# Gated cross-attention with a routed feed-forward: a ring of eight, spare places for weights, and a new order behind the attention

**Trace summary.** How to read it: one execution, slowest core, us unless ns; L and a number is a source line. 1 busy time by engine, 2 the same in 40 slices (tenths; PEclk the granted TensorE clock), 3 DMA queues, 4 the chain that set the end, 5 groups by cost and what they waited for, 6 DMA issues and landing times.

```text
span 552.7 us, 10423 instructions
## 1 busy us (share of the span) xinstructions
PE 501.2 (91%) x3388; PEld 328.2 (59%) x3389; DVE 416.3 (75%) x1471; ACT 358.4 (65%) x349; POOL 121.8 (22%) x96
## 2 busy tenths in 40 slices
PE   7896869677999988999999999898899999999993
PEld 5441313103444553555565554797899999999992
DVE  4899997889986799995789895675666666666630
ACT  1899999999999999999999997420111111111110
POOL 2000000060021071021265121344222222222222
PEclk9799999779999989999999999999999999999998
DMA  4103940045523046143384523479766666666541
GB/s 136 40 0 113 423 160 1 0 158 193 163 78 95 2 159 201 49 133 98 87 226 123 173 97 106 119 219 255 206 181 189 188 182 188 189 187 188 178 106 19
DMA packets 32832, 77.48 MB, mean 140 GB/s; under 512 B 4471, under 2 KB 25591, under 8 KB 26647
## 3 DMA queue, kind: packets, MB, share of 16 engines
q1 hardware_dynamic: 24848, 67.22, 35.8%
q0 software_dynamic: 7344, 9.72, 9.5%
q10 hardware_dynamic: 599, 0.02, 0.1%
HBM read 60.65 MB, written 16.29 MB: 139 GB/s over the span
## 4 chain that ended last, share of the span: by engine, by line
PE 53%; ACT 29%; DVE 9%; DMA 3%; issue 2%; SPq 1%; POOL 0%; POOLq 0%
PE h_ps L718 20%; ACT hbuf L571 19%; PE y_bank L730 19%; PE rho L683 10%; ACT hbuf L577 8%; DVE hbuf L889 5%; PE misc L663 3%; DMA w_st<-in_w 1%; ACT hgT L600 1%; PE xsT_bank L672 1%; DMA hgT<-in_x 1%; DVE stats L856 1%; DMA out<-y_sb,meta 1%; SPq L374 1%; SPq L375 1%
## 5 line engine op out<-in xcount | busy, mean ns | idle before, releaser
L571 ACT ACTIVATE hbuf<-hbuf 128x2048 f32<-128x2048 f32 (+3 forms) x160 | 231.5, 1500 | 12.6 <-DVE hbuf L889 12.6
L889 DVE TENSOR_SCALAR hbuf<-featT,txtb 128x512 f32<-128x512 f32 x490 | 202.8, 480 | 25.4 <-PE rho L683 24.3
L683 PE MATMUL rho<-hbuf,wpad 128*32 128x512 f32 x1232 | 165.8, 622 | 28.3 <-ACT hbuf L577 17.9
L718 PEld LDWEIGHTS h_ps<-xsT,w_st 128*128 128x128 f32 x1280 | 150.2, 193 | 31.2 <-issue 29.1
L718 PE MATMUL h_ps<-xsT,w_st 128*128 128x128 f32 x1280 | 156.0, 279 | 5.9 <-issue 3.0
L730 PE MATMUL y_bank<-w_sb,hgT 128*128 x640 | 149.0, 383 | 1.9 <-DVE y_sb L1071 1.7
L600 ACT ACTIVATE hgT<-h_ps 128x1024 f32<-128x1024 f32 x40 | 40.8, 1020 | 154.8 <-PE h_ps L718 154.7
L515 POOL DMA_INDIRECT out<-y_sb,meta x40 | 76.9, 1924 | 282.7 <-DVE y_sb L1071 146.7
L730 PEld LDWEIGHTS y_bank<-w_sb,hgT 128*128 128x128 f32 x640 | 117.4, 190 | 31.4 <-issue 17.6
L683 PEld LDWEIGHTS rho<-hbuf,wpad 128*32 128x32 f32 x1232 | 30.1, 110 | 116.1 <-ACT hbuf L577 45.5
L1055 DVE STREAM_TRANSPOSE xsT<-xs 32x64 f32<-32x64 f32 x352 | 83.0, 236 | 8.0 <-DMA xs<-row_scratch 3.5
(11 more groups left out here) (132 smaller groups left out, 188.2 us busy)
## 6 DMA issues: line engine op xcount, KB each, us to landing
w_st<-in_w SPq DMA_DIRECT2D x40, 1024.0 KB, 4.9
w_sb<-in_w SPq DMA_DIRECT2D x8, 1024.0 KB, 13.2
xs<-row_scratch SPq DMA_DIRECT2D x40, 132.5 KB, 4.5
row_scratch<-pad SPq DMA_DIRECT2D x33, 132.5 KB, 19.9
x_res<-in_x SPq DMA_DIRECT2D x4, 512.0 KB, 5.8
out<-x_res SPq DMA_DIRECT2D x4, 512.0 KB, 3.8
hgT<-in_x SPq DMA_DIRECT2D x3, 512.0 KB, 4.0
out<-y_sb,meta POOLq DMA_INDIRECT x40, 6.1
```

What stands on the lines that cost most here:

```text
L571: ins = s.activation(h, h, ACT.Tanh)
L683: ins = t.matmul(rho[q % 2][32 * j:32 * j + 32, :], wpad[:, c, 31 - r:63 - r], hbuf[:, k % HB, j, :], start=(k == 0), stop=(last and c == ...
L718: ins = t.matmul(h_ps[:, k * P:(k + 1) * P], w1_st[:, par, c, k * P:(k + 1) * P], xsT[:, par, c, :], start=(c == 0), stop=(c == DC - 1))
L889: ins = v.tensor_scalar(hbuf[:, k % HB, j:j + 1, :], featT[:, c, q:q + 1, :], txtb[:, c, bb, CG * r + j:CG * r + j + 1], None, ALU.add)
```

**Starting point.**

| what | before |
| --- | --- |
| median of 3 runs | 553.99 us |
| span of the profiled execution | 552.7 us |
| TensorE matmul busy | 501.2 us (91%) |
| VectorE busy | 416.3 us (75%) |
| ScalarE busy | 358.4 us (65%) |
| GpSimd busy | 121.8 us (22%) |
| moved by DMA | 77.48 MB, mean 140 GB/s |

**Task.**

```python
h   = tanh(txt_proj[:, None] + feat_proj[:, :, None] + b)     # b, 1024, 77, 256
rho = einsum('bftd,d->bft', h, w[:, 0]) + (1 - qm)[:, None] * NEG
att = softmax(rho, axis=-1)
txt_h = einsum('bft,btd->bfd', att, textual_features)
x = x + tanh(g_xattn) * (tanh(txt_h @ Wcw.T + bcw) * features + tanh(txt_h @ Wcb.T + bcb))
# second half, on the layer norm of x
probs = softmax(x @ router_w.T); vals, idx = top_k(probs, 2)
for e in range(8):
    out += sum(where(idx == e, vals, 0))[:, None] * (gelu(x @ w1[e].T) @ w2[e].T)
x = x + tanh(g_ffn) * out
```

**Modification.**

`HB` goes from 4 to 8. The steps that rank the experts and build the table become generators; inside a quarter one step of them is taken after each text sum of VectorE, from block 8 on, instead of in one piece at blocks 11 and 13. TensorE turns a quarter's scores behind the next quarter's first score block, not ahead of it. The w1 of tiles 16, 17 and 18 is loaded into buffers 0 to 2 of the ring, each as soon as its last score block is done. The rows of tiles 18 and 19 are turned by TensorE and copied, no longer turned by VectorE's 32x32 transposes. The lists of places now reach to 180, so that the tiles 13 to 18 and the last quarter's settling are placed by them too, in another order. The entries shown for one quarter stand for quarters 1 to 3, and `TURNED` is 20. The cut diff:

```diff
-HB = 4
+HB = 8
+SPARE = 3
+class Tie:
+    def __init__(self, eng, sem):
+        self.eng, self.sem, self.n = eng, sem, 0
+    def __call__(self, ins):
+        self.n += 1
+        ins.then_inc(self.sem, 1)
+        yield
+        self.eng.wait_ge(self.sem, self.n)
...
-        PE_S = {4: "count"}
-        ACT_S = [{}, {(1, 2): "exp", (3, 0): "tanh", (5, 2): "exp_router"},
-                 {(2, 1): "exp", (4, 0): "tanh", (6, 1): "exp_router"},
-                 {(2, 1): "exp", (4, 0): "tanh", (6, 1): "exp_router"}]
-        DVE_S = {3: ("scores_out",), 4: ("mask",), 5: ("gates",), 6: ("affine",), 7: ("scale", "top2", "x2"),
-                 8: ("place",), 11: ("ranks",), 13: ("table",), 22: ("x1",)}
+        PE_S = [{}, {0: ("turn_scores",), 4: ("count",)},
...
+                 {2: ("turn_scores",), 8: ("count",)}]
+        ACT_S = [{}, {(2, 0): "exp", (4, 0): "tanh", (6, 0): "exp_router"},
...
+                 {(0, 0): "exp", (6, 0): "tanh", (10, 0): "exp_router"}]
+        DVE_S = [{}, {3: ("scores_out",), 4: ("mask",), 5: ("gates",), 6: ("affine",),
+                  7: ("scale", "top2", "x2"), 8: ("place", "ranks", "table"), 22: ("x1",)},
...
+                 {0: ("scores_out",), 1: ("mask",), 2: ("gates", "affine", "scale", "top2", "x2"),
+                  4: ("place", "ranks"), 10: ("table", "x1")}]
-        UP2 = (..., 149, 159)
+        UP = (..., 148, 153, 163, 166, 170, 172, 175)
+        UP2 = (..., 149, 153, 164, 167, 170, 174, 176)
+        TURN = (..., 145, 151, 160, 162, 168, 168, 174, 178)
+        DOWN = (..., 142, 150, 161, 164, 169, 171, 174, 175)
+        DOWN2 = (..., 144, 151, 162, 165, 169, 171, 174, 178)
+        GELU = (..., 148, 154, 157, 168, 172, 177, 177, 179)
-        XOUT = (..., 141, 149, 156)
+        XOUT = (..., 141, 149, 155, 160, 160, 162, 169, 174, 176, 178)
+        YOUT = (..., 144, 152, 155, 160, 163, 166, 171, 174, 176)
+        END = 180
+        def w1_at(i):
+            if isinstance(i, int) and SURE - SPARE <= i < SURE:
+                return hbuf[:, i - SURE + SPARE].rearrange("p (c u) m -> p c (u m)", c=DC)
+            return w1_st[:, i % 2]
...
             def w1_load(i, par):
                 e = sp.value_load(tab_e[0:1, bass.ds(i, 1)], min_val=0, max_val=E - 1)
-                if not (isinstance(i, int) and i < 2):
+                if isinstance(i, int) and SURE - SPARE <= i < SURE:
+                    sp.wait_ge(h_used, NBLK * NQ - HB + i - SURE + SPARE + 1)
+                    sp.dma_start(w1_at(i), w1[:, bass.ds(e, 1)]...).then_inc(spare_in[i - SURE + SPARE], 16)
+                    return
+                if isinstance(i, int) and i in (SURE, SURE + 1):
+                    sp.wait_ge(hg_ok, SURE - SPARE)
+                elif not (isinstance(i, int) and i < 2):
                     sp.wait_ge(hg_ok, i - 1)
...
-            rows_of(16, 17)
+            rows_of(16)
             weights_of(15)
+            rows_of(17)
+            weights_of(16, 17)
             rows_of(18)
-            weights_of(16, 17)
+            weights_of(18)
             pads(3)
-            weights_of(18)
-            sp.wait_ge(table_ok, NQ)
-            weights_of(SURE)
+            sp.wait_ge(table_ok, 3 + 1)
+            weights_of(19)
             settled(3)
-            rows_of(SURE)
-            rows_of(SURE + 1)
+            weights_of(20)
+            rows_of(19, 20, 21)
             x1_store(3)
...
                 for j in range(summed(q, k)[1]):
                     ins = v.tensor_scalar(hbuf[:, k % HB, j:j + 1, :], ...)
-                ins.then_inc(sum_ok, 1)
+                    if j == summed(q, k)[1] - 1:
+                        ins.then_inc(sum_ok, 1)
+                    if waiting and next(waiting[0], "done") == "done":
+                        waiting.pop(0)
...
-                tlink(v.tensor_tensor(left[:], cum[:, 0, :], worked[:], ALU.subtract))
+                yield from tie(v.tensor_tensor(left[:], cum[:, 0, :], worked[:], ALU.subtract))
...
-            x_out(18, 2, 5)
-            x_out(19, 3, 5)
+                        x_out(i, i % 4, None if i < TURNED else i // 4 + 1)
```

More of the change, by code:

```diff
@@ L77, with all_of @@
 P_LINKS = 1
+SPARE = 3
 def in_register(eng, value):
     return value if isinstance(value, int) else eng.to_reg(value)
+class Tie:
[6 more added lines that the diff above has]
+        self.eng.wait_ge(self.sem, self.n)
+def all_of(steps):
+    for _ in steps:
+        pass
 class Link:
@@ L268, in flamingo_moe @@
         w1_in = [sem("w1_in0"), sem("w1_in1")]
+        spare_in = [sem("spare_in" + str(n)) for n in range(SPARE)]
         xsT_ps_ok = sem("xsT_ps_ok")
@@ L306, in flamingo_moe @@
[L306 to L309, removed]
-        LAST = NQ * NBLK
+        PE_P = {0: (0, "route"), 1: (1, "turn"), 4: (1, "project0"), 6: (1, "project1"), 7: (1, "route"),
+            14: (2, "turn"), 17: (2, "project0"), 19: (2, "project1"), 20: (2, "route"),
+            27: (3, "turn"), 30: (3, "project0"), 32: (3, "project1"), 33: (3, "route")}
@@ new lines, in flamingo_moe @@
+        DVE_P = {0: (1, "stats"), 3: (1, "norm"), 6: (1, "turned"), 9: (1, "projected0"),
+            11: (1, "projected1"), 13: (2, "stats"), 16: (2, "norm"), 19: (2, "turned"),
+            22: (2, "projected0"), 24: (2, "projected1"), 26: (3, "stats"),
+            29: (3, "norm"), 32: (3, "turned"), 35: (3, "projected0"),
+            37: (3, "projected1"), 38: (3, "routed")}
+        LAST = NQ * NBLK
+        PE_S = [{},
+                 {0: ("turn_scores",), 4: ("count",)},
+                 {0: ("turn_scores",), 4: ("count",)},
+                 {0: ("turn_scores",), 4: ("count",)},
+                 {2: ("turn_scores",), 8: ("count",)}]
@@ new lines, in flamingo_moe @@
+        ACT_S = [{},
+                 {(2, 0): "exp", (4, 0): "tanh", (6, 0): "exp_router"},
+                 {(2, 0): "exp", (4, 0): "tanh", (6, 0): "exp_router"},
+                 {(2, 0): "exp", (4, 0): "tanh", (6, 0): "exp_router"},
+                 {(0, 0): "exp", (6, 0): "tanh", (10, 0): "exp_router"}]
+        DVE_S = [{},
+                 {3: ("scores_out",), 4: ("mask",), 5: ("gates",), 6: ("affine",),
+                  7: ("scale", "top2", "x2"), 8: ("place", "ranks", "table"),
+                  22: ("x1",)},
+                 {3: ("scores_out",), 4: ("mask",), 5: ("gates",), 6: ("affine",),
+                  7: ("scale", "top2", "x2"), 8: ("place", "ranks", "table"),
+                  22: ("x1",)},
+                 {3: ("scores_out",), 4: ("mask",), 5: ("gates",), 6: ("affine",),
+                  7: ("scale", "top2", "x2"), 8: ("place", "ranks", "table"),
+                  22: ("x1",)},
+                 {0: ("scores_out",), 1: ("mask",), 2: ("gates", "affine", "scale", "top2", "x2"),
+                  4: ("place", "ranks"), 10: ("table", "x1")}]
@@ new lines, in flamingo_moe @@
+        UP = (56, 65, 71, 81, 87, 102, 105, 116, 121, 126, 133, 140, 148, 153, 163, 166, 170, 172,
+            175)
+        UP2 = (57, 67, 73, 84, 90, 103, 108, 119, 123, 129, 134, 140, 149, 153, 164, 167, 170, 174,
+            176)
+        TURN = (55, 58, 67, 74, 84, 94, 103, 109, 119, 125, 130, 134, 145, 151, 160, 162, 168, 168,
+            174, 178)
+        DOWN = (60, 71, 81, 88, 97, 110, 119, 124, 127, 136, 142, 150, 161, 164, 169, 171, 174, 175)
+        DOWN2 = (63, 76, 83, 96, 99, 113, 120, 125, 130, 137, 144, 151, 162, 165, 169, 171, 174, 178)
@@ L311, in flamingo_moe @@
+        GELU = (60, 71, 79, 87, 96, 106, 116, 121, 126, 133, 140, 148, 154, 157, 168, 172, 177, 177,
+            179)
+        XOUT = (60, 68, 72, 84, 89, 104, 108, 119, 123, 130, 134, 141, 149, 155, 160, 160, 162, 169,
+            174, 176, 178)
+        YOUT = (74, 82, 91, 101, 113, 122, 124, 130, 134, 144, 152, 155, 160, 163, 166, 171, 174, 176)
+        PLACED = len(UP)
+        END = 180
+        TURNED = len(TURN)
+        GATES = 15
         PE_TILE = {}
@@ L314, in flamingo_moe @@
             for i, g in enumerate(places):
-                if g < LAST:
-                    PE_TILE.setdefault(g, []).append((name, i))
-        ACT_TILE = {g: i for i, g in enumerate(GELU) if g < LAST}
+                PE_TILE.setdefault(g, []).append((name, i))
+        ACT_TILE = {}
+        for i, g in enumerate(GELU):
+            ACT_TILE.setdefault(g, []).append(i)
         DVE_TILE = {}
@@ L320, in flamingo_moe @@
             for i, g in enumerate(places):
[L321 to L325, removed]
+                DVE_TILE.setdefault(g, []).append((name, i))
+        assert len(UP) == SURE and len(DOWN) == SURE - 1 and len(XOUT) == SURE + 2
+        assert len(YOUT) == SURE - 1 and len(GELU) == SURE
+        OWN = tuple(tuple(map(int, q)) for q in ("3332201001001001001001001001001001001001",
+               "3333333333111100000000000000000000000000",
+               "3333333333111100000000000000000000000000",
+               "3333333333111100000000000000000000000000"))
         def summed(q, k):
```

(219 more changed lines are left out.)

12 lines of the change are left out of this document (3 added, 9 removed).

**Estimate beforehand.** ScalarE's tanh stream bounds the kernel to about 250 us, then TensorE is nearly full too, and behind the attention only TensorE counts. 553.99 - 1.5 - 3.5 + 0.6 = 549.6 us, range 546.5 to 552.8.

**Effect.** New time over old: 0.9967, so close to no change.

The kernel after takes 551.97 us (median of 20 runs, 551.20 to 555.92) against 554.07 us (20 runs, 553.10 to 556.02): a ratio of 0.9967, 95% interval 0.9955 to 0.9980. That is 2.1 us faster, where 4.4 were forecast.

What follows compares the result with a forecast made beforehand.

Steps and rivals of the forecast that it cites:

- strongest rival: In three quarters ScalarE waits for exp behind the moved turn, tile 19's rows come late: 556 us; chance slower 0.08.
- late rows of tile 19: Behind the attention: the reordered last routing delays the rows of tile 19, part of the way to 556 us.
- The attention term: In the attention: deeper ring and strewn rank steps remove part of ScalarE's 4.5 us of waits for VectorE's sums, 1.5 us.
- The discount: In the attention: part of ScalarE's 4.5 us of waits fell where TensorE was the limit, so 1.5 us was counted.
- The terms behind the attention: From tile 14 to tile 20: 3.5 us of waits given back, two added turns cost about 0.6 us.
- The waits named: Behind attention, 5 us: result copy behind VectorE's routing, w1 (7.66 us DMA), 1.52 us of issue ahead of tile 19.
- Behind tile 20 nothing changes: From tile 20 to the kernel's end: no gain or loss of time.

**Why the prediction was wrong in size.**

The forecast was 549.6 us, 4.4 us faster, as the sum of three terms: minus 1.5 us in the attention, minus 3.5 behind it, plus 0.6 for two added turns. The way was right and the size was twice the measured 2.1 us.

**The main cause: the turn of the scores in its new place cost 3.2 us.** The kernel after moved TensorE's turn of a quarter's scores from ahead of the next quarter's first score block to behind it, and in the last quarter also behind half a down projection (1.93 us). ScalarE, whose tanh stream paces the attention, waited 3.0 us for its exp at 261 to 264 us, and TensorE ran dry behind it. With only the turn put back ahead the kernel took 548.75 us against 551.97; put between the score block and the half projection it took 550.25. The forecast named this wait as its strongest rival, to be met in each of three quarters, and gave it no price in the sum. It came in one quarter only, the one where a tile's piece shared the place: in the other two ScalarE had no such wait. That quarter is also the one where TensorE is the limit, and with the score block alone ahead of the turn the exp still waited 1.2 us there. The other half of that rival, late rows of tile 19, did not come: TensorE waited for none.

**The attention term, minus 1.5 us, failed.** Up to the first down projection behind the attention the kernel after was 0.2 us faster, the added turn set aside. That is two terms. The ring itself was undersized: alone, in the kernel before, it took the time from 554.33 to 550.25 us. The forecast had read ScalarE's waits for sums, 4.5 us beside the longest at the start (1.1 us of them also in the first 20 us, and still there with the ring of eight), and discounted them because TensorE would be the limit part of the time. Up to 250 us the ring brought 2.1 to 2.2 us, more than the forecast gave it for the whole attention: ScalarE's waits of 1.7 us between 20 and 100 us fell away, and so did VectorE's 4.9 us of waiting for a free buffer there. The discount was wrong in its reason. TensorE was indeed the limit from about 252 us on, all but 8 us of the chain before, but it enters that stretch when ScalarE's stream lets it, and a lead at the entry is kept to the end: with the ring alone TensorE entered 2.2 us earlier and left 2.9 earlier (the difference in the start taken off), and took 93.9 us between against 94.7. The other term is the turn's cost, which took all of it: in the kernel after the same up projection began at 309.25 us, before at 309.20, and with the turn ahead at 306.32.

**The terms behind the attention, minus 3.5 and plus 0.6 us, held.** The stretch from the first down projection behind the attention to tile 20's up projection shrank by 2.9 us, 0.37 of it a turn moved ahead, so 2.5 us net against 2.9 forecast. The waits named went: no DMA of w1 and no gap of 1.52 us are left in the chain there. How much is owed to the w1 in the ring and how much to the turns on TensorE no run took apart. What stays is a wait of 0.7 us at a turn of rows and one of 1.1 us ahead of tile 17's down projection, the end of a chain over GpSimd: eight scatters of the last quarter's rows, one each 1.3 us from 366.68 us, then an add of 6.36 us, which VectorE's copy of the row data waits for, and behind that the result copy.

**"Behind tile 20 nothing changes" held** to within 0.1 us: from its up projection to the end both kernels take 152.7 us.

The terms do not add freely. By medians, against 554.33 us: the ring alone minus 4.1; the rest of the change on top of it, with the turn in its old place, minus 1.5 (548.75 against 550.25); the turn's new place plus 3.2. The rest is worth 1.5 and not 2.5 us on top of the ring, because in the kernel before the ring alone already shortens the stretch behind the attention, by 1.3 us (51.84 against 53.14). In the traces that is the gap of 1.52 us ahead of tile 19: with the ring alone the load of the tile's rows landed after 2.6 us and not 3.7, and VectorE's 4.0 us of transposes behind it ended in time for TensorE. That the ring causes the quicker landing is not shown, as each kernel has one trace.

**What to carry to other kernels.**

When an engine that paces a stage must now and then take a step of another chain (here the exp), follow that chain back through every engine's program order and look at what shares the place of its links: a deeper buffer ahead of the engine does not cover a wait at such a step. Where the limit passes from one engine to the next, time won ahead of the handover is kept: do not write it off because the second engine is full behind it. Move one link only after looking at what stands behind it on the next engine, or the wait just moves, as it did from the exp to the gates' tanh. And time the parts of a bundled change alone: the one-number edit was worth 4.1 us, and the whole bundle 2.1.

**What was not expected of the hardware's profile.**

A lead outlived a stretch in which TensorE had almost nothing to spare. From 240 to 300 us its matmuls were busy for 59.14 of 60 us before, and with the ring alone the same work from about 250 us to the end of the attention took only 0.8 us less (93.9 against 94.7 us); yet it ended 2.9 us sooner, as it had begun 2.2 us sooner. The Trainium skill warns of such a share (Perfetto Trace Analysis, "Identifying the Most-Contended Engine": matmul busy time is not a good measure of how close TensorE is to its roofline, as pipelined matmuls look smaller in the trace; the share of weight-load busy time is one of two to take instead). In this stretch the trace does not bear out the weight-load share as a sign of time to spare. Weight loads were busy for 34.14 of those 60 us before and for 34.51 with the ring alone, against 56.57 of 60 us before in the stretch from 420 to 480 us, where tiles alone run. The mix makes the difference: a score block has 0.16 us of weight loads to 1.06 us of matmuls, half an up projection 1.86 to 2.05. How much time TensorE can give back is read from the time between two marks of the same work.
